# Attention and mixture-of-experts block: the product of value sum and mask flags on ScalarE instead of GpSimd

## The chip, the cores and the metric

One core of a Trainium2 chip runs the whole program as one launch. The metric is the device time of one execution in microseconds (us). Three executions of the kernel before were timed, and a further one was taken with the hardware profiler.

## What is computed

Two residual layers over 16 sequences of 512 tokens with 128 features, all in fp32. The first is an attention with a mask that is a little unusual, the second a mixture of eight experts in four groups.

```
x = x + attention(layernorm(x), W)
x = x + experts(layernorm(x), macro_w, micro_w, gate_w, up_w, down_w)

attention:  q, k, v = split(x @ W)
            scores = triu(q @ k.T / sqrt(1.0));  scores[scores == 0] = -9e15
            out = softmax(scores) @ v
experts:    one group of four by sigmoid(x @ macro_w), both of its experts weighted by
            sigmoid(x @ micro_w);  out = sum over them of w * down(silu(gate(x)) * up(x))
```

A row of scores whose entries are all masked gets equal weights of 1/512 over all tokens, so its output is the mean of all value rows of the sequence. The kernel treats that case apart: a flag per row (1/512 where everything is masked, 0 elsewhere) times the sum of all value rows is added to the residual.

## The kernel before

**Tiles.** A sequence ("batch" below) is four tiles of 128 tokens by 128 features. The attention part runs over 16 batches, the expert part over 67 slots of 128 tokens that were sorted by group through a scratch tensor in DRAM.

**Order.** Each engine has its own instruction list, written out by hand; nothing reorders it. The attention part is a software pipeline: `attention_steps` calls the `step(k)` of each engine for k from -3 to 17, and in step k an engine works on several batches at once (`live(k, late)` says whether batch k - late exists). Engines meet only through semaphores: `wait_ge` ahead of an instruction holds the whole engine at that point, with everything behind it in its list.

**GpSimd (POOL), step k.** `scatter(k-5)` sends four tiles of finished rows to DRAM by indirect DMA (L441); `deviations2(k-3)` raises the variance of the second layernorm to the power -1/2 (L437); `deviations1(k+2)` does it for the first (L433); steps 0 to 3 then have a part of the weight splitting, `lower_weights` (L492, L495); last is `residual(k-1)`: a multiply `resid = vtot * u512` over 128x512 (L461) and an add `resid += xres` of the same size (L465).

**ScalarE (ACT), step k.** Copies of q (L602) and z (L579) from PSUM, softmax exponentials (L558), the first normalisation (L597), `exp_logits(k-3)` for the router (L575), copies of the transposed probabilities (`copy_probsT`, L565), of the transposed inputs (L583, L569) and of the value sum (`copy_vtot`, L590). The step's last instruction is `copy_probsT(k-1, 3)`.

**VectorE (DVE), step k.** Masking (L684, L692), `scale_logits(k-3)` (L791; writes `slog`, waits for `deviations2(k-3)` of GpSimd), `find_masked(k-1)` (L701; the flags `u512`), `new_x(k-2)` (L763; reads `resid`), layernorm statistics and the router's small operations.

**TensorE (PE), step k.** Among others `transpose_x2(k-3)` (L1213), `transpose_probs` in four parts (L1193; the first two parts of batch k-1 at the end of step k, the last two in step k+1), `attend` (L1264, waits for the copy of z) and `scores` (L1181). The first part of `transpose_probs` waits for all four exponentials of its batch.

So one batch's last exponential stands behind an earlier batch's router exponential in ScalarE's list:

```
                if live(k, 3):
                    exp_logits(k - 3)
                if live(k, 1):
                    softmax_exp(k - 1, 3)
```

Of the kernel before, what the change touches and what calls it, by code (L numbers as in the profile page):

```python
# [9 lines left out]
ALU = mybir.AluOpType  # L10
ACT = mybir.ActivationFunctionType
AX = mybir.AxisListType

P = 128
# [28 lines left out]
def preln_attention_moe_kernel(nc, x_d, w_d, macro_d, micro_d, gate_d, up_d, down_d, out_d):  # L43
    B, S, D = x_d.shape
    NT = S // P
    T = B * S
    G, _, EPG = micro_d.shape
    F = gate_d.shape[2]
    EF = EPG * F
# [14 lines left out]
    R1 = 3  # L64
# [14 lines left out]
    with ctx:  # L79
        def sb(name, shape, dt=F32):  # L80
            return ctx.enter_context(nc.sbuf_tensor(name, shape, dt))

        def sem(name):
            return ctx.enter_context(nc.semaphore(name))
# [40 lines left out]
        vtot = [sb(f"vtot{r}", [P, D]) for r in range(R1)]  # L125
        u512 = [sb(f"u512_{r}", [P, NT]) for r in range(R1)]
        resid = [sb(f"resid{r}", [P, NT, D]) for r in range(R1)]
# [118 lines left out]
        vt_done = sem("vt_done")  # L246
        o_ready = sem("o_ready")
        masked_found = sem("masked_found")
        resid_step = sem("resid_step")
        x1_step = sem("x1_step")  # L250
        x2T_ready = sem("x2T_ready")
# [32 lines left out]
        out_sent = [sem(f"out_sent{r}") for r in range(R2)]  # L284

        N_CONST = 9
        LN1, MEAN1, RES, X1, LN2, PICK, WEIGHT, COUNT = 4, 5, 2, 6, 10, 7, 8, 2
        FIRST_TABLE = 14
        TABLE = 15

# [10 lines left out]
        def attention_steps(step):  # L301
            for k in STEPS:
                step(Turn(R1, 0, k))

        def live(k, late):
            return not isinstance(k.trip, int) or 0 <= k.off - late < B
# [88 lines left out]
        def _(pool):  # L395
# [58 lines left out]
                    scatter_tile(n, i)  # L454

            def residual(n):
                pool.wait_ge(masked_found, n.count(1, 1))
                pool.wait_ge(vt_done, n.count(1, 1))
                if n.has(R1):
                    pool.wait_ge(x1_step, (n - R1).count(X1, X1))  # L460
                nc.gpsimd.tensor_tensor(resid[n.buf][:, :, :], vtot[n.buf][:, None, :].to_broadcast([P, NT, D]),  # L461
                                        u512[n.buf][:, :, None].to_broadcast([P, NT, D]), ALU.mult).then_inc(resid_step, 1)
                pool.wait_ge(res_in[n.buf], n.round * 16 + 16)
                pool.wait_ge(resid_step, n.count(RES, 1))
                nc.gpsimd.tensor_tensor(resid[n.buf][:, :, :], resid[n.buf][:, :, :], xres[n.buf][:, :, :],  # L465
                                        ALU.add).then_inc(resid_step, 1)

            def step(k):
                if live(k, 5):
                    scatter(k - 5)  # L470
                if live(k, 3):
                    deviations2(k - 3)
                if live(k, -2):
                    deviations1(k + 2)
                if isinstance(k.trip, int) and k.off in range(G):
                    lower_weights(k.off)
                if live(k, 1):
                    residual(k - 1)
                if isinstance(k.trip, int) and k.off == 1:

                    nc.gpsimd.iota(tileat[:, :, :], pattern=[[REGION, G], [P, T // P]], base=0, channel_multiplier=0,
                                   allow_small_or_imprecise_dtypes=True)
                    nc.gpsimd.iota(tileend[:, :, :], pattern=[[REGION, G], [P, FIRST + G]], base=P, channel_multiplier=0,
                                   allow_small_or_imprecise_dtypes=True)
                    nc.gpsimd.iota(rowbase[:, :], pattern=[[P, REST]], base=0, channel_multiplier=0,
                                   allow_small_or_imprecise_dtypes=True)
                    nc.gpsimd.iota(slotno[:, :, :], pattern=[[0, G], [1, FIRST]], base=0, channel_multiplier=0,
                                   allow_small_or_imprecise_dtypes=True).then_inc(slots_numbered, 1)
# [56 lines left out]
        def _(act):  # L545
# [10 lines left out]
            def softmax_exp(n, i):  # L556
                act.wait_ge(s_masked, n.count(NT, i + 1))
                nc.scalar.activation(probs[n.buf][:, OFF[i]:OFF[i] + WIDTH[i]], negs[i % 2][:, 0:WIDTH[i]], ACT.Exp,  # L558
                                     bias=negmax[n.buf][:, i:i + 1], scale=-1.0,
                                     accum_out=psums[n.buf][:, i:i + 1]).then_inc(p_done, 1)  # L560

            def copy_probsT(n, m):
                act.wait_ge(pT_ready, n.count(NT, m + 1))
                w = S - m * P
                nc.scalar.activation(probsT[m][:, 0:w], ps_pt[m % 2][:, 0:w], ACT.Copy).then_inc(pT_done, 1)  # L565

            def copy_x2T(n):
                act.wait_ge(x2T_ready, n.count(1, 1))
                nc.scalar.activation(x2T[:, :], ps_tr[:, :], ACT.Copy).then_inc(x2T_done, 1)  # L569

            def exp_logits(n):
                act.wait_ge(log_scaled, n.count(1, 1))
                if n.has(1):
                    act.wait_ge(picked, (n - 1).count(PICK, 1))
                nc.scalar.activation(elog[:, :, :], slog[:, :, :], ACT.Exp, scale=-1.0).then_inc(exp_done, 1)  # L575

            def copy_zT(n):
                act.wait_ge(z_ready, n.count(1, 1))
                nc.scalar.activation(zT[:, :], ps_z[:, :], ACT.Copy).then_inc(z_done, 1)  # L579

            def copy_xT(n):
                act.wait_ge(xT_ready, n.count(1, 1))
                nc.scalar.activation(xnT[n.buf][:, :], ps_tr[:, :], ACT.Copy,  # L583
                                     accum_out=xsum[n.buf][:, :]).then_inc(xT_done, 1)

            def copy_vtot(n):
                act.wait_ge(vt_ready, n.count(1, 1))
                if n.has(R1):
                    act.wait_ge(resid_step, (n - R1).count(RES, 1))
                nc.scalar.activation(vtot[n.buf][:, :], ps_vtot, ACT.Copy).then_inc(vt_done, 1)  # L590

            def norm1(n, tiles):
                act.wait_ge(shift1, n.count(1, 1))
                if n.has(R1):
                    act.wait_ge(z_ready, (n - R1).count(1, 1))
                for i in tiles:
                    nc.scalar.activation(xn[n.buf][:, i, :], xin[n.buf][:, i, :], ACT.Identity,  # L597
                                         bias=norm1s[n.buf][:, i, 0:1], scale=norm1s[n.buf][:, i, 1:2]).then_inc(ln1_norm, 1)

            def copy_q(n):  # L600
                act.wait_ge(q_ready, n.count(1, 1))
                nc.scalar.activation(qT[n.buf][:, :], ps_o[:, :], ACT.Copy).then_inc(q_done, 1)  # L602

            def step(k):
                if live(k, 0):
                    copy_q(k)
                if live(k, 2):
                    copy_zT(k - 2)
                if live(k, 1):
                    softmax_exp(k - 1, 2)  # L610
                if live(k, -1):
                    norm1(k + 1, (0, 1))
# [4 lines that stand above are left out]
                if live(k, -1):  # L617
                    norm1(k + 1, (2, 3))
                if live(k, 1):
                    copy_probsT(k - 1, 0)  # L620
                    copy_probsT(k - 1, 1)
                if live(k, -1):
                    copy_xT(k + 1)
                if live(k, 0):
                    softmax_exp(k, 0)
                    copy_vtot(k)
                if live(k, 1):
                    copy_probsT(k - 1, 2)
                if live(k, 2):
                    copy_x2T(k - 2)  # L630
                if live(k, 0):
                    softmax_exp(k, 1)
                if live(k, 1):
                    copy_probsT(k - 1, 3)

            attention_steps(step)

# [30 lines left out]
        def _(dve):  # L668
# [28 lines left out]
            def find_masked(n):  # L697
                dve.wait_ge(s_masked, n.count(NT, NT))
                if n.has(R1):
                    dve.wait_ge(resid_step, (n - R1).count(RES, 1))  # L700
                nc.vector.tensor_scalar(u512[n.buf][:, :], negmax[n.buf][:, :], ALL_MASKED, 1.0 / S, ALU.is_gt,  # L701
                                        ALU.mult).then_inc(masked_found, 1)

# [718 lines left out]
```

## Time and profile before

| what | value |
|---|---|
| median of 3 timed runs | 416.21 us (415.92 to 416.3) |
| profiled execution: its own time | 417.78 us |
| profiled execution: span, first to last instruction | 415.7 us |
| attention part, all engines | to about 190 us of the span |
| busy: TensorE, VectorE | 378.5 us, 313.5 us |
| busy: GpSimd, ScalarE | 250.5 us, 226.4 us |
| mean granted TensorE clock | 0.948 of full speed |

The span is a little shorter than the execution's own time, and the profiled execution took 1.57 us more than the median of the timed ones. Busy time is an average over both parts; what a change in the attention part is worth has to be read from the steps of that part.

### The profile page before, as it was taken

The numbers are of one execution on the slowest core, as the hardware profiler recorded it, in microseconds if no ns is written. First come the engines' busy times: TensorE is split into PE (matmuls) and PEld (weight loads), VectorE is DVE, ScalarE is ACT, GpSimd is POOL, SyncE is SP. The second block draws the span as 40 slices with busy tenths as digits, with TensorE's granted clock in tenths as the row PEclk, the third lists the DMA queues.
The fourth block names the chain that finished last, engine by engine and source line by source line (L and its number), as shares of the span: only waits on it lengthen the run. The fifth ranks groups of instructions, "written<-read, shape, count | busy, mean of one in ns | idle before, by whom it ended". The sixth has DMA issues, their size and how long they took to land. (4 is left out here: it accounts for less than half of the span.)

```text
span 415.7 us, 9758 instructions
## 1 busy us (share of the span) xinstructions
PE 378.5 (91%) x2315; PEld 297.8 (72%) x2316; DVE 313.5 (75%) x1400; ACT 226.4 (54%) x577; POOL 250.5 (60%) x305
## 2 busy tenths in 40 slices
PE   5579989999999999886999999999999999999980
PEld 4346667777777777665678888878888787878860
DVE  3298989999999988876498877776767777776750
ACT  3357767778878888533645444445444444445420
POOL 5179757888888887765745845454545454454430
PEclk9969989999999999967699999999999999999985
DMA  9902112222232111020101211111111111111100
GB/s 231 312 15 65 51 34 71 80 91 91 83 98 88 60 54 36 28 69 29 48 26 54 64 51 54 41 54 39 47 51 60 52 39 48 39 48 35 39 19 6
DMA packets 36883, 25.96 MB, mean 62 GB/s; under 512 B 4711, under 2 KB 34792, under 8 KB 36848
## 3 DMA queue, kind: packets, MB, share of 16 engines
q1 hardware_dynamic: 31840, 16.69, 14.9%
q0 software_dynamic: 4192, 8.66, 6.0%
q10 hardware_dynamic: 816, 0.20, 0.3%
q8 instruction: 14, 0.23, 0.2%
q14 instruction: 21, 0.17, 0.1%
HBM read 16.40 MB, written 9.33 MB: 62 GB/s over the span
## 5 line engine op out<-in xcount | busy, mean ns | idle before, releaser
L512 POOL DMA_INDIRECT out_dram<-outb,rowin x67 | 67.9, 1014 | 96.0 <-DVE outb L1136 72.5
L1117 DVE TENSOR_TENSOR hl<-bank,hh 128x512 fp32r<-128x512 f32 x67 | 46.3, 691 | 49.0 <-ACT hh L659 48.8
L1380 PE MATMUL bank<-wds,hh 128*128 x268 | 73.0, 324 | 1.0 <-DVE outb L1136 1.0
L441 POOL DMA_INDIRECT sorted_rows<-row,place x64 | 62.9, 983 | 17.4 <-issue 16.0
L1329 PE MATMUL bank<-wguh,yh 128*128 x134 | 65.6, 490 | 0.0
L1125 DVE SCALAR_TENSOR_TENSOR hid<-act_g,rowin,bank 128x256 f32<-128x256 f32 x134 | 57.8, 472 | 2.1 <-PE bank L1331 2.0
L653 ACT ACTIVATE act_g<-bank 128x512 f32<-128x512 f32 x67 | 40.0, 598 | 34.6 <-PE bank L1331 34.6
L648 ACT ACTIVATE yh<-bank 128x128 fp32r<-128x128 f32 x67 | 18.5, 277 | 72.6 <-PE bank L1342 72.6
L1380 PEld LDWEIGHTS bank<-wds,hh 128*128 128x128 f32 x268 | 51.2, 191 | 4.2 <-issue 1.2
L1330 PE MATMUL bank<-wgul,yh 128*128 x134 | 54.0, 403 | 0.0
L1331 PE MATMUL bank<-wguh,yl 128*128 x134 | 54.0, 403 | 0.0
L1181 PE MATMUL bank<-xnT,qT 128*128 128x512 f32 (+3 forms) x128 | 47.1, 451 | 7.2 <-DVE negmax L692 6.8
L1201 PE MATMUL bank<-probsT,xn 128*128 128x512 f32 (+3 forms) x128 | 46.8, 448 | 0.3
L1382 PE MATMUL bank<-wds,hl 128*128 x201 | 45.1, 224 | 0.0
L1359 PE MATMUL bank<-ident,hid 128*128 128x128 f32 x268 | 42.4, 281 | 2.7 <-DVE hid L1125 1.6
L1359 PEld LDWEIGHTS bank<-ident,hid 128*128 128x128 f32 x268 | 29.1, 142 | 21.4 <-DVE hid L1125 14.0
L558 ACT ACTIVATE probs<-negs,negmax 128x512 f32<-128x512 f32 (+1 forms) x64 | 35.7, 558 | 13.3 <-DVE negmax L692 13.2
L659 ACT ACTIVATE hh<-bank 128x512 fp32r<-128x512 f32 x67 | 39.8, 594 | 4.5 <-PE bank L1359 3.9
L1382 PEld LDWEIGHTS bank<-wds,hl 128*128 128x128 f32 x201 | 38.7, 192 | 2.9
L565 ACT ACTIVATE probsT<-bank 128x512 f32<-128x512 f32 (+1 forms) x64 | 27.8, 435 | 21.0 <-PE bank L1193 19.6
L506 POOL TENSOR_SCALAR yn<-rowin 128x128 f32<-128x128 f32 x67 | 29.6, 442 | 5.5 <-DMA rowin<-sorted_rows 2.0
L684 DVE TENSOR_SCALAR zmask<-bank 128x512 f32<-128x512 f32 (+1 forms) x64 | 30.9, 482 | 2.4 <-PE bank L1183 1.4
(164 smaller groups left out, 858.4 us busy)
## 6 DMA issues: line engine op xcount, KB each, us to landing
rowin<-sorted_rows SPq DMA_DIRECT2D x67, 68.0 KB, 1.8
xin<-in_L_attn_x_dram SPq DMA_DIRECT2D x16, 256.0 KB, 2.7
xres<-in_L_attn_x_dram SPq DMA_DIRECT2D x16, 256.0 KB
out_dram<-outb,rowin POOLq DMA_INDIRECT x67, 2.3
wgu<-in_L_ffn_gate_w_dram SPq DMA_DIRECT2D x4, 256.0 KB, 6.3
wgu<-in_L_ffn_up_w_dram SPq DMA_DIRECT2D x4, 256.0 KB, 6.0
wd<-in_L_ffn_down_w_dram SPq DMA_DIRECT2D x4, 256.0 KB, 6.2
sorted_rows<-row,place POOLq DMA_INDIRECT x64
```

The source lines that it names most:

```text
L441: nc.gpsimd.indirect_dma_start(out=scratch, out_offset=bass.IndirectOffsetOnAxis(ap=place[n.buf][:, i:i + 1], axis=0), in_=row[n.buf][:, i ...
L512: nc.gpsimd.indirect_dma_start(out=out_d.rearrange("b s d -> (b s) d"), out_offset=bass.IndirectOffsetOnAxis(ap=rowin[s.buf][:, TOKEN:TOKE ...
L1117: nc.vector.tensor_tensor(hl[n.buf % 2][:, :], ps_ht[:, :], hh[n.buf % 2][:, :].bitcast(F32), ALU.subtract).then_inc(hl_done, 1)
L1125: nc.vector.scalar_tensor_tensor(out=hid[s.buf % 2][:, e * F:(e + 1) * F], in0=act_g[s.buf % 2][:, e * F:(e + 1) * F], scalar=rowin[s.buf] ...
L1181: nc.tensor.matmul(ps_s[i % 2][:, 0:WIDTH[i]], qT[n.buf][:, i * P:(i + 1) * P], xnT[n.buf][:, i * P:S], start=True, stop=False)
L1201: mm = nc.tensor.matmul(ps_z[:, 0:(j + 1) * P], xn[n.buf][:, j, :], probsT[m][:, 0:(j + 1) * P], start=m == 0, stop=m == NT - 1)
L1329: nc.tensor.matmul(out, hi, whi, start=start, stop=False)
L1330: nc.tensor.matmul(out, hi, wlo, start=False, stop=False)
L1331: return nc.tensor.matmul(out, lo, whi, start=False, stop=stop)
L1359: last = nc.tensor.transpose(ps_ht[:, c * P:(c + 1) * P], hid[n.buf % 2][:, c * P:(c + 1) * P], ident[:, :])
L1380: last = nc.tensor.matmul(ps_out[:, 0:2 * D], hi, wdc, start=c == 0, stop=c == NC - 1)
L1382: nc.tensor.matmul(ps_out[:, 0:D], lo, wdc[:, 0, :], start=False, stop=False)
```

## The change

The multiply leaves GpSimd. Instead ScalarE gets a new function `weigh_masked`, which makes the same product as four activations of 128x128, one per tile, with the flag of each row as the activation's scale. It stands at the end of ScalarE's step, behind `copy_probsT(k-1, 3)`. A new semaphore `masked_rows` counts the four; GpSimd's `residual` waits for all four of its batch and then only adds. Waits that guarded `vtot` and `u512` against reuse now wait for `masked_rows` of three batches earlier.

```
-        LN1, MEAN1, RES, X1, LN2, PICK, WEIGHT, COUNT = 4, 5, 2, 6, 10, 7, 8, 2
+        LN1, MEAN1, RES, X1, LN2, PICK, WEIGHT, COUNT = 4, 5, 1, 6, 10, 7, 8, 2
...
             def residual(n):
-                pool.wait_ge(masked_found, n.count(1, 1))
-                pool.wait_ge(vt_done, n.count(1, 1))
-                if n.has(R1):
-                    pool.wait_ge(x1_step, (n - R1).count(X1, X1))
-                nc.gpsimd.tensor_tensor(resid[n.buf][:, :, :], vtot[n.buf][:, None, :].to_broadcast([P, NT, D]),
-                                        u512[n.buf][:, :, None].to_broadcast([P, NT, D]), ALU.mult).then_inc(resid_step, 1)
                 pool.wait_ge(res_in[n.buf], n.round * 16 + 16)
-                pool.wait_ge(resid_step, n.count(RES, 1))
+                pool.wait_ge(masked_rows, n.count(NT, NT))
                 nc.gpsimd.tensor_tensor(resid[n.buf][:, :, :], resid[n.buf][:, :, :], xres[n.buf][:, :, :],
                                         ALU.add).then_inc(resid_step, 1)
...
+            def weigh_masked(n):
+                act.wait_ge(masked_found, n.count(1, 1))
+                act.wait_ge(vt_done, n.count(1, 1))
+                if n.has(R1):
+                    act.wait_ge(x1_step, (n - R1).count(X1, X1))
+                for i in range(NT):
+                    nc.scalar.activation(resid[n.buf][:, i, :], vtot[n.buf][:, :], ACT.Copy,
+                                         scale=u512[n.buf][:, i:i + 1]).then_inc(masked_rows, 1)
...
                 if live(k, 1):
                     copy_probsT(k - 1, 3)
+                    weigh_masked(k - 1)
```

ScalarE's list, from the last copies of one step to the router exponential of the next. Before:

```order
L558 ACTIVATE probs,psums<-negs,negmax 128x384
L565 ACTIVATE probsT<-bank 128x128
L602 ACTIVATE qT<-bank 128x512
L579 ACTIVATE zT<-bank 128x512
L558 ACTIVATE probs,psums<-negs,negmax 128x256
L597 ACTIVATE xn<-xin,norm1s 128x128 x2
L575 ACTIVATE elog<-slog 128x48
```

After (line numbers of the changed kernel):

```order
L553 ACTIVATE probs,psums<-negs,negmax 128x384
L560 ACTIVATE probsT<-bank 128x128
L593 ACTIVATE resid<-vtot,u_1 128x128 x4
L606 ACTIVATE qT<-bank 128x512
L574 ACTIVATE zT<-bank 128x512
L553 ACTIVATE probs,psums<-negs,negmax 128x256
L601 ACTIVATE xn<-xin,norm1s 128x128 x2
L570 ACTIVATE elog<-slog 128x48
```

The four new activations stand between the copy of the fourth part of `probsT` and the copies of q and z. GpSimd's list over a little more than one step, before:

```order
L461 TENSOR_TENSOR resid<-vtot,u_0 128x512
L465 TENSOR_TENSOR resid<-resid,xres 128x512
L441 DMA sorted_rows<-row,place 33664x136 x4
L437 TENSOR_TENSOR row<-row,halfneg 128x4
L433 TENSOR_TENSOR norm1s<-vareps,halfneg 128x4
L461 TENSOR_TENSOR resid<-vtot,u_1 128x512
```

After:

```order
L460 TENSOR_TENSOR resid<-resid,xres 128x512
L442 DMA sorted_rows<-row,place 33664x136 x4
L438 TENSOR_TENSOR row<-row,halfneg 128x4
L434 TENSOR_TENSOR norm1s<-vareps,halfneg 128x4
L460 TENSOR_TENSOR resid<-resid,xres 128x512
```

The multiply is gone from it; the add, the four scatters and both power operations keep their order, and the add is now the instruction that waits for ScalarE.

## Rows read from the trace of the kernel before

**Rows 1.** The profile page, busy time of TensorE over the span.

```profile
PE 378.5 (91%) x2315; PEld 297.8 (72%) x2316; DVE 313.5 (75%) x1400; ACT 226.4 (54%) x577; POOL 250.5 (60%) x305
```

**Rows 2.** Windows: stretch, length; busy PE, PEld, DVE, ACT, POOL; clock, DMA share, GB/s.

```profile
110.00:120.00 10.00, 10.00 (x65) 7.29 (x64) 9.47 (x63) 8.17 (x26) 8.49 (x9) 1.00 0.26 82
```

**Rows 3.** Timeline of TensorE: start, duration (us), line, operation, tiles, [idle before <-releaser].

```profile
120.36 0.61 PE L1193 MATMUL bank<-ident,probs 128*128 128x128 f32 x4
...
126.20 0.31 PE L1193 MATMUL bank<-ident,probs 128*128 128x128 f32 x1
...
128.19 1.16 PE L1264 MATMUL bank<-wqkv,zT 128*128 128x128 f32 x8
...
130.10 0.60 PE L1193 MATMUL bank<-ident,probs 128*128 128x128 f32 x4
```

**Rows 4.** Timeline of VectorE, two consecutive steps.

```profile
119.05 0.21 DVE L791 TENSOR_TENSOR slog<-bank,row 128x48 f32<-128x48 f32 x1 [0.34 <-issue]
...
128.79 0.21 DVE L791 TENSOR_TENSOR slog<-bank,row 128x48 f32<-128x48 f32 x1 [0.33 <-issue]
```

**Rows 5.** Timeline of GpSimd, the same stretch.

```profile
120.16 1.04 POOL L461 TENSOR_TENSOR resid<-vtot,u 128x512 f32<-128x512 f32 x1 [0.22 <-DVE u L701]
121.35 1.28 POOL L465 TENSOR_TENSOR resid<-resid,xres 128x512 f32<-128x512 f32 x1
122.79 1.06 POOL L441 DMA_INDIRECT sorted_rows<-row,place  x1 [0.17 <-issue]
...
127.66 1.04 POOL L437 TENSOR_TENSOR row<-row,halfneg 128x4 f32<-128x4 f32 x1
```

**Rows 6.** Timeline of ScalarE, the same stretch.

```profile
119.56 0.23 ACT L575 ACTIVATE elog<-slog 128x48 f32<-128x48 f32 x1
119.69 0.39 ACT L558 ACTIVATE probs<-negs,negmax 128x128 f32<-128x128 f32 x1
...
120.08 0.86 ACT L597 ACTIVATE xn<-xin,norm1s 128x128 f32<-128x128 f32 x2
...
126.55 0.28 ACT L565 ACTIVATE probsT<-bank 128x128 f32<-128x128 f32 x1
126.72 0.59 ACT L602 ACTIVATE qT<-bank 128x512 f32<-128x512 f32 x1
127.54 0.60 ACT L579 ACTIVATE zT<-bank 128x512 f32<-128x512 f32 x1 [0.22 <-PE bank L1201]
```

**Rows 7.** Timeline of ScalarE and VectorE in the first batches.

```profile
45.27 0.26 ACT L565 ACTIVATE probsT<-bank 128x128 f32<-128x128 f32 x1
...
56.84 0.28 ACT L565 ACTIVATE probsT<-bank 128x128 f32<-128x128 f32 x1 [0.21 <-PE bank L1193]
...
46.98 0.21 DVE L791 TENSOR_TENSOR slog<-bank,row 128x48 f32<-128x48 f32 x1
```

**Rows 8.** Timeline of TensorE, VectorE and ScalarE in the last batches.

```profile
181.57 1.70 PE L1193 MATMUL bank<-ident,probs 128*128 128x128 f32 x7
...
186.31 0.31 PE L1193 MATMUL bank<-ident,probs 128*128 128x128 f32 x1
...
189.41 0.21 DVE L791 TENSOR_TENSOR slog<-bank,row 128x48 f32<-128x48 f32 x1 [1.57 <-POOL row L437]
...
189.65 0.24 ACT L575 ACTIVATE elog<-slog 128x48 f32<-128x48 f32 x1 [1.33 <-DVE slog L791]
```

**Rows 9.** Timeline of TensorE, two starts after idle time.

```profile
23.25 1.19 PE L1181 MATMUL bank<-xnT,qT 128*128 128x256 f32 x2 [6.82 <-DVE negmax L692]
...
178.03 1.85 PE L1225 MATMUL bank<-wcent,x2T 128*128 128x12 f32 x8 [1.92 <-DVE posm L672]
```

**Rows 10.** Windows of TensorE alone: stretch, length, busy, granted clock, DMA share, GB/s.

```profile
26.00:28.00 2.00, 1.85 (x6) 0.61 0.01 4
...
178.00:180.00 2.00, 1.97 (x9) 0.50 0.14 33
...
184.00:186.00 2.00, 2.00 (x9) 0.86 0.40 104
```

More of the change, by code:

```diff
@@ L248, in preln_attention_moe_kernel @@
         masked_found = sem("masked_found")
+        masked_rows = sem("masked_rows")
         resid_step = sem("resid_step")
@@ L588, in copy_vtot @@
                 if n.has(R1):
-                    act.wait_ge(resid_step, (n - R1).count(RES, 1))
+                    act.wait_ge(masked_rows, (n - R1).count(NT, NT))
                 nc.scalar.activation(vtot[n.buf][:, :], ps_vtot, ACT.Copy).then_inc(vt_done, 1)
+            def weigh_masked(n):
[6 more added lines that the diff above has]
+                                         scale=u512[n.buf][:, i:i + 1]).then_inc(masked_rows, 1)
             def norm1(n, tiles):
@@ L699, in find_masked @@
                 if n.has(R1):
-                    dve.wait_ge(resid_step, (n - R1).count(RES, 1))
+                    dve.wait_ge(masked_rows, (n - R1).count(NT, NT))
                 nc.vector.tensor_scalar(u512[n.buf][:, :], negmax[n.buf][:, :], ALL_MASKED, 1.0 / S, ALU.is_gt,
```

## The prediction

> **What bounds the kernel now.** I read the page first: TensorE is busy 378.5 us of the span, far ahead of the others [rows 1]. The windows show that in the middle of the attention part it has no idle time at all, at full clock, while VectorE is busy 9.47 of 10 us, GpSimd 8.49 and ScalarE 8.17 [rows 2]. Then the timelines. Router scaling (`slog`) starts at 119.05 and 128.79, so a step takes 9.74 us [rows 4]; the transposes of the next batch's probabilities start at 120.36 and 130.10, the same pace [rows 3]. TensorE sets it, but two others are close. VectorE's `slog` starts after 0.33 us of idle, put down to issue, and GpSimd's second power operation ended at 127.66 + 1.04 = 128.70, 0.09 before [rows 4, 5]: GpSimd's list is the wait that ends last there. And `attend` follows ScalarE's copy of z (127.54 + 0.60 = 128.14) by 0.05 us [rows 3, 6]. So neither GpSimd nor that place of ScalarE's list can be delayed for nothing.
>
> **What the change removes.** GpSimd loses the multiply, 1.04 us, and the 0.15 us to the next start: 121.35 - 120.16 = 1.19 us of each step [rows 5]. Its other work of a step stays: the add, four scatters and the power operation take from 121.35 to 128.70, 7.35 us [rows 5].
>
> **What it adds.** Four activations of 128x128 from SBUF with one per-row operand. The trace has no such instruction; the nearest rows bound it. A 128x128 copy without a per-row operand takes 0.28 us, a 128x128 exponential with one (its bias) 0.39, and two normalisations with two (bias and scale) 0.86 together; elog runs 0.23 us, yet the next starts 0.13 after it, so consecutive ones overlap by 0.10 and a normalisation takes (0.86 + 0.10) / 2 = 0.48 [rows 6]. Four take at least 3 x 0.18 + 0.28 = 0.82 and at most 3 x 0.38 + 0.48 = 1.62; I take the exponential's, which has the same number of per-row operands: 3 x 0.29 + 0.39 = 1.26 us. The Trainium skill ("ScalarE: Activation LUTs", What ACT_TABLE_LOAD costs) prices one at 186 ns + 0.833 ns per element + 93 ns for the pointer operand, less 93 of overlap: by it the four would be an estimated 1.27 us.
>
> **What it moves: the add's release.** This is the large term. Before, GpSimd began `residual` when `find_masked` was done, at 120.16 [rows 5]. Now the add waits for activations that stand behind the copy of the fourth transpose, which starts at 126.55 [rows 6]. The first begins 0.17 later, as q's copy does now (126.72), and the fourth ends at 126.55 + 0.17 + 1.26 = 127.98; the add could start at 128.07 (0.09 for the hand-over, as above), not 121.35. Behind the add wait the four scatters, the second power operation and the first. The power operation would end 7.35 us later, at 135.42, and `slog`, which needs it, would start at 135.51 instead of 128.79. Behind `slog` waits ScalarE's router exponential, behind that the last softmax exponential, for which TensorE's first transposes of that batch wait, and the fourth transposes of that batch lead to the next product. So it is a ring that goes round once per step, and it sets a new pace:
>
> - `slog` to the router exponential where ScalarE waits: 189.65 - 189.41 = 0.24 [rows 8]
> - to TensorE's first transposes: 120.36 - 119.56 = 0.80 [rows 3, 6]
> - on to the copy of the fourth part, TensorE without a gap: 126.55 - 120.36 = 6.19 [rows 3, 6]
> - the four activations done: 0.17 + 1.26 = 1.43, and hand-over 0.09
> - add, scatters, power: 7.35, and hand-over 0.09 [rows 4, 5]
>
> Sum 16.19 us, against 9.74 now. The 1.19 us that GpSimd saves are in it already, and lost.
>
> **How many rounds.** The ring runs through the scatters from the round that ends with `slog` of batch 2. First batches: the copy at 45.27 [rows 7] comes later because batch 0's activations push the z copy; in the middle of the trace that copy has 0.22 us of idle and 0.10 overlap in front [rows 6], so 1.26 - 0.09 less 0.32 = 0.85 later. Then 45.27 + 0.85 + 1.43 + 0.09 + 1.28 (add) + 1.04 + 0.09 = 50.05 for `slog` of batch 0 (46.98 before [rows 7]). From it to the next copy took 56.84 - 46.98 = 9.86; with 1.43 + 0.09 + 1.28 + 1.04 + 0.09 that is 13.79 and puts `slog` of batch 1 at 63.84. Then twelve rounds of 16.19, and a last one in which TensorE has fewer matmuls: 186.31 - 181.57 = 4.74 [rows 8] instead of 126.20 - 120.36 = 5.84 [rows 3], so 15.09. `slog` of batch 14 comes at 63.84 + 194.3 + 15.1 = 273.2, not at 189.41 [rows 8]: 83.8 us later. What follows it, the expert part, keeps its length.
>
> **The clock.** In this ring TensorE stands still each round: `attend` starts at about 129.0 (q's copy after the activations, then z), the scores end 1.9 us after it (130.10 - 128.19 [rows 3]), and the transposes wait until 135.51 + 0.24 + 0.80 = 136.55: 5.6 us. The trace shows what follows idle time. After 6.82 us idle TensorE restarted at 23.25 and got the full clock only in the window 26 to 28 (0.61 of full on average, so from about 27.6): 4.3 us at half, 1.2 GHz. After 1.92 us idle it restarted at 178.03 at half and rose in 184 to 186 (0.86, from about 184.6): 6.5 us [rows 9, 10]. At half clock the matmuls of the ring take twice as long, so a round loses half of that time: 2.15 to 3.25, I take 2.7 us, twelve times (the last round's rows hold their own slow stretch): 32.4 us. The Trainium skill ("TensorE: Matmul & The Clock Gate", HAM oscillation) says that a wait which comes back in every tile can put the clock down in every tile, so that each restarts slow; by that rule the loss recurs, as in this term, and both rows above agree with it.
>
> **Sum.** 83.8 + 32.4 = 116.2 us. On the profiled execution's 417.78 that is 534.0; on the median, 1.57 lower, 416.21 + 116.2 = **532 us**. The activations' bounds (0.82, 1.62) move it by -6 and +5, the clock's by -7 and +7: 519 to 545 for this case.
>
> **Rivals.**
> - *The ring without the clock loss*: the clock holds over 5.6 us of idle. Against it, a fall after 1.92 us [rows 9, 10]; for it, that a rise inside other work would cost the ring less. 416.2 + 83.8 = 500 us.
> - *The clock never recovers inside the ring*: 6.19 doubles, 12 x 6.2 = 74 us: 574. Speaks for it the 6.5 us row; against it that TensorE works 6 us and more without a gap once it restarts.
> - *Only ScalarE's list counts*: GpSimd's wait is hidden somewhere that I overlooked, and only z's copy and `attend` come 0.85 us later in each of some 15 steps, with TensorE gapless behind: 429 us. It decides if `slog` can go without the power operation of the round; the 0.09 us between them speaks against it [rows 4, 5].
> - *Faster*: GpSimd's list is what `slog` waits for now (0.33 us per step), and the multiply's 1.19 us exceed that. If the products were ready when GpSimd came to the add, about 12 x 0.33 = 4 us would go: 412. It decides only if ScalarE ends them before 120.16; rows 6 put the instruction ahead of them at 126.55. The Trainium skill ("GPSIMD Engine Reference", Engine selection) advises against GpSimd for elementwise work, which would make this the outcome; rows 5 and 6 speak against it here, since the add that follows stays on GpSimd.
> - *No change at all*: needs both delays to be hidden; no row shows a cover.
>
> **Chances.** Ring with clock loss 0.64, ring without 0.17, clock low throughout 0.07, ScalarE alone 0.07, faster 0.03, no change 0.02. The range reaches from the ring without clock loss at its cheapest activations (494, rounded to 492) to a little above the likeliest case's upper end (555). A measurement of this kernel tells about 0.2% from no change: faster 0.03, same 0.02, slower 0.95.
>
> **What would show it.** Right: the add on GpSimd with a long idle before it, released by `resid` of ScalarE; steps of 16 to 19 us between `slog` rows, each with a long wait for the power operation; TensorE idle 5 to 6 us per step ahead of the first transposes, waiting for probs, and a granted clock of 0.5 after it; expert part unchanged in length. Wrong: steps near 10 us with the add released early, or `slog` not waiting for GpSimd. A wrong size would come from activations outside 0.82 to 1.62 us, or from the clock.

## The result and the profile after

The change makes the kernel slower: 523.55 us (median of 4 runs, 522.96 to 524.4) against 416.06 for the kernel before on the same chip (median of 4, 415.55 to 416.3). The ratio is 1.2587 with a 95% interval of 1.2565 to 1.2609. The forecast was 532, with 492 to 555 as its range. The profiled execution took 522.96 us, with a span of 521.1; before it was 417.78 with 415.7.

Three lines of the page answer to [rows 1]: the busy time of each engine, then two of the costliest groups (line of the changed kernel, operation, count | busy us, mean ns | idle time ahead of it and what ended most of it).

```profile
PE 403.7 (77%) x2315; PEld 311.7 (60%) x2316; DVE 320.9 (62%) x1400; ACT 243.9 (47%) x641; POOL 232.7 (45%) x289
...
L1198 PE MATMUL bank<-ident,probs 128*128 128x128 f32 x160 | 38.7, 357 | 63.6 <-ACT probs L553 63.6
L460 POOL TENSOR_TENSOR resid<-resid,xres 128x512 f32<-128x512 f32 x16 | 20.3, 1267 | 143.1 <-ACT resid L593 143.1
```

GpSimd did lose its 16 multiplies; its busy time fell by 250.5 - 232.7 = 17.8 us. But it now stands 143.1 us ahead of its 16 adds, released by ScalarE's products. TensorE, which was bound by its own work, waits 63.6 us ahead of the transposes of the probabilities, and it is busy 25 us longer with the same 2315 matmuls, so they ran at a lower clock (the mean granted clock is 0.896 of full, against 0.948).

GpSimd's timeline answers to [rows 5]; two rounds of it (start, duration, line, operation, [idle before <- releaser]):

```profile
127.85 1.27 POOL L460 TENSOR_TENSOR resid<-resid,xres 128x512 f32<-128x512 f32 x1 [9.78 <-ACT resid L593]
129.29 1.04 POOL L442 DMA_INDIRECT sorted_rows<-row,place  x1 [0.17 <-DVE wtop L858]
...
134.13 1.05 POOL L438 TENSOR_TENSOR row<-row,halfneg 128x4 f32<-128x4 f32 x1
145.44 1.27 POOL L460 TENSOR_TENSOR resid<-resid,xres 128x512 f32<-128x512 f32 x1 [9.28 <-ACT resid L593]
```

The list of a round is the old one without the multiply. It does nothing for 9.78 us, and then everything in it is late. VectorE's router scaling answers to [rows 4], two consecutive rounds:

```profile
135.26 0.21 DVE L796 TENSOR_TENSOR slog<-bank,row 128x48 f32<-128x48 f32 x1 [6.12 <-issue]
...
152.87 0.21 DVE L796 TENSOR_TENSOR slog<-bank,row 128x48 f32<-128x48 f32 x1 [6.13 <-POOL row L438]
```

The power operation on `row` ends at 134.13 + 1.05 = 135.18, and `slog` starts 0.08 later. The first row names "issue" and the second the power operation; the place is the same, so the first is to be read like the second. These rounds are 17.61 us apart, where a step took 9.74. On ScalarE, answering to [rows 6]:

```profile
126.27 0.28 ACT L560 ACTIVATE probsT<-bank 128x128 f32<-128x128 f32 x1
126.44 1.26 ACT L593 ACTIVATE resid<-vtot,u 128x128 f32<-128x128 f32 x4
127.61 0.58 ACT L606 ACTIVATE qT<-bank 128x512 f32<-128x512 f32 x1
...
135.51 0.24 ACT L570 ACTIVATE elog<-slog 128x48 f32<-128x48 f32 x1 [5.58 <-DVE slog L796]
```

The four activations take 1.26 us, and the add follows 0.15 after the last. On TensorE, answering to [rows 3]:

```profile
128.73 1.16 PE L1269 MATMUL bank<-wqkv,zT 128*128 128x128 f32 x8 [0.71 <-ACT zT L574]
...
136.19 1.11 PE L1198 MATMUL bank<-ident,probs 128*128 128x128 f32 x4 [5.38 <-ACT probs L553]
```

It stands still for 5.38 us in this round. The four transposes behind that take 1.11 us where they took 0.61. The windows of TensorE over two restarts, answering to [rows 10] (stretch, length, busy, granted clock, DMA share, GB/s):

```profile
134.00:136.00 2.00, 0.00 (x0) 0.95 0.10 35
136.00:138.00 2.00, 1.81 (x6) 0.50 0.00 1
138.00:140.00 2.00, 2.00 (x10) 0.70 0.43 130
...
154.00:156.00 2.00, 2.00 (x7) 0.50 0.17 47
156.00:158.00 2.00, 2.00 (x10) 0.50 0.31 92
158.00:160.00 2.00, 2.00 (x5) 0.58 0.00 0
```

After each idle stretch the matmuls run at 0.50, the 1.2 GHz level. The restart at 136.19 has 0.70 in the window 138 to 140, so 0.4 of it at full: it rose at about 139.2, after 3.0 us. The one at 153.79 has 0.58 in 158 to 160, so it rose at about 159.7, after 5.9 us.

### The profile page after: what moved, and what is told of

Read it like the earlier page. It is cut to its first block and busy times, and to the rows that moved or that the text cites. A ratio compares the mean times of both kernels' runs of the same rounds, so it can differ in the third digit from the quotient of the medians.

```text
span 521.1 us, 9806 instructions
## 1 busy us (share of the span) xinstructions
PE 403.7 (77%) x2315; PEld 311.7 (60%) x2316; DVE 320.9 (62%) x1400; ACT 243.9 (47%) x641; POOL 232.7 (45%) x289
## 5 line engine op out<-in xcount | busy, mean ns | idle before, releaser
L1198 PE MATMUL bank<-ident,probs 128*128 128x128 f32 x160 | 38.7, 357 | 63.6 <-ACT probs L553 63.6
L460 POOL TENSOR_TENSOR resid<-resid,xres 128x512 f32<-128x512 f32 x16 | 20.3, 1267 | 143.1 <-ACT resid L593 143.1
L1198 PEld LDWEIGHTS bank<-ident,probs 128*128 128x128 f32 x160 | 26.3, 185 | 84.5 <-ACT probs L553 71.4
L1186 PE MATMUL bank<-xnT,qT 128*128 128x512 f32 (+3 forms) x128 | 54.4, 512 | 6.6 <-DVE negmax L697 6.1
L796 DVE TENSOR_TENSOR slog<-bank,row 128x48 f32<-128x48 f32 x16 | 3.3, 207 | 86.9 <-issue 70.5
L1206 PE MATMUL bank<-probsT,xn 128*128 128x512 f32 (+3 forms) x128 | 51.7, 487 | 0.5 <-ACT probsT L560 0.2
```

The costliest lines, as they stand in the source:

```text
L1186: nc.tensor.matmul(ps_s[i % 2][:, 0:WIDTH[i]], qT[n.buf][:, i * P:(i + 1) * P], xnT[n.buf][:, i * P:S], start=True, stop=False)
L1198: last = nc.tensor.transpose(ps_pt[m % 2][:, i * P:(i + 1) * P], probs[n.buf][:, at:at + P], ident[:, :])
L1206: mm = nc.tensor.matmul(ps_z[:, 0:(j + 1) * P], xn[n.buf][:, j, :], probsT[m][:, 0:(j + 1) * P], start=m == 0, stop=m == NT - 1)
```

## The experiments

All are timed against the kernel before on the same chip. They ask in turn: is it the place of the wait or the price of the activations; how much is the clock; can the ring be opened with the activations kept; and what then remains.

**The wait without the activations.** The kernel before, its multiply on GpSimd, and one wait more: ahead of the multiply, for the fourth copy of the transposed probabilities, behind which the change puts its activations.

```
             def residual(n):
                 pool.wait_ge(masked_found, n.count(1, 1))
                 pool.wait_ge(vt_done, n.count(1, 1))
+                pool.wait_ge(pT_done, n.count(NT, NT))
```

> The kernel before, with one wait more and nothing else: GpSimd's residual (multiply and add as before) also waits until ScalarE has copied the fourth transpose of its batch. No activation is added, no multiply taken away. Ring theory (the place of the wait sets the pace, not what the product costs): 0.24 + 0.68 + 6.19 + 0.28 (the copy) + 0.09 + 1.19 (multiply) + 7.41 = 16.1 us per round at full clock, and the clock loss as in the changed kernel, so about the changed kernel's time: 518 to 527 us. Rival (the four activations are what costs): within 1% of 416 us.

It took 524.37 us (523.59 to 524.7) against 415.45; ratio 1.2603 [1.2551, 1.2655]. GpSimd's timeline:

```profile
124.76 1.04 POOL L462 TENSOR_TENSOR resid<-vtot,u 128x512 f32<-128x512 f32 x1 [9.54 <-ACT probsT L566]
125.95 1.28 POOL L466 TENSOR_TENSOR resid<-resid,xres 128x512 f32<-128x512 f32 x1
```

One line without any change of work gives the whole slowdown. In this ring the multiply of GpSimd, 125.95 - 124.76 = 1.19 us to the add's start, stands where the change has its activations. So the cause is where GpSimd waits, not that ScalarE makes the product.

**TensorE kept at work while it waits.** The changed kernel, with matmuls of the identity, whose results nobody reads, ahead of the transposes in twelve steps. Each of the 22 multiplications in a step is two matmuls in the trace.

```
                 if live(k, 0):
                     scores(k, 0)
+                if 5 <= k.off <= 16:
+                    keep_clock(22)
                 if live(k, 1):
                     transpose_probs(k - 1, 0)
```

> The changed kernel; in steps 5 to 16 TensorE multiplies the identity 22 times (about 4.8 us at full clock) into a free part of PSUM while it waits ahead of the first transposes. Ring theory with a clock loss of about 2 us a round: the granted clock stays at full, rounds shrink from 18.2 to 16.1 us, total 495 to 503 us. Rival (the excess over 16.1 us is not the clock's): total stays within 1% of 523 us.

It took 502.03 us (501.23 to 502.82) against 415.45; ratio 1.2078 [1.2027, 1.2129]. TensorE's timeline, a window of all engines (busy PE, PEld, DVE, ACT, POOL; clock, DMA share, GB/s), and VectorE's timeline:

```profile
124.12 5.13 PE L1160 MATMUL bank<-ident 128*128 128x128 f32 x44
129.67 0.66 PE L1198 MATMUL bank<-ident,probs 128*128 128x128 f32 x4 [0.42 <-ACT probs L553]
```

```profile
120.00:140.00 20.00, 18.16 (x131) 14.88 (x130) 12.48 (x74) 12.45 (x38) 9.53 (x9) 1.00 0.14 43
```

```profile
63.96 0.21 DVE L796 TENSOR_TENSOR slog<-bank,row 128x48 f32<-128x48 f32 x1 [0.70 <-issue]
...
128.75 0.21 DVE L796 TENSOR_TENSOR slog<-bank,row 128x48 f32<-128x48 f32 x1 [6.13 <-issue]
...
144.90 0.21 DVE L796 TENSOR_TENSOR slog<-bank,row 128x48 f32<-128x48 f32 x1 [6.12 <-POOL row L438]
...
257.38 0.21 DVE L796 TENSOR_TENSOR slog<-bank,row 128x48 f32<-128x48 f32 x1 [3.78 <-issue]
```

With the clock held at full, the round is 16.15 us, and from the second to the eleventh it stays within 16.14 to 16.18; the first is 16.33, as in the change, and the twelfth 15.54. More work on TensorE made the kernel 523.55 - 502.03 = 21.5 us faster (20.9 when each is counted from its own kernel before): this is what the clock costs in the change, or a little less than all of it, since in the last round the added matmuls ran past the wait (to 261.9) and it took 17.60 us against 16.00. What is left, 502.03 - 415.45 = 86.6 us, is the ring.

**The add behind the power operation.** The changed kernel; GpSimd does the add a step later, behind the power operation that router scaling needs, and so off the ring. ScalarE's list stays.

```
                 if live(k, 3):
                     deviations2(k - 3)
+                if live(k, 2):
+                    residual(k - 2)
                 if live(k, -2):
                     deviations1(k + 2)
                 ...
-                if live(k, 1):
-                    residual(k - 1)
```

> The changed kernel with GpSimd's add of a batch moved one step on, behind the second power operation, so that scatters and power operation no longer stand behind the wait; the four activations stay where the change put them. Ring theory: the ring is cut, what is left is ScalarE's 1.2 us ahead of the copies of q and z, 0.85 us a step on TensorE: 425 to 433 us. Rival (the add's lateness hurts by itself, through the new rows that read it, or the activations cost more than their place): over 450 us.

It took 426.99 us (426.84 to 428.7); ratio 1.0281 [1.0237, 1.0326]. TensorE's timeline has one wait left, for the copy of z, which the activations push back in ScalarE's list:

```profile
125.95 1.16 PE L1269 MATMUL bank<-wqkv,zT 128*128 128x128 f32 x8 [0.71 <-ACT zT L574]
```

The step is 10.55 us: 0.82 more than 9.73, where the rival "only ScalarE's list counts" had worked out 0.85 and 429 us in all. That rival was a true cost, hidden under a larger one.

**The add behind the power operation, the activations split.** In addition ScalarE does two of its activations behind the first copy of the transposes and two ahead of the copy of the value sum, so that none stands ahead of z. (`weigh_masked` gets its tiles as a second argument.)

```
                     copy_probsT(k - 1, 0)
+                    weigh_masked(k - 1, (0, 1))
                     copy_probsT(k - 1, 1)
                 ...
+                if live(k, 1):
+                    weigh_masked(k - 1, (2, 3))
+                if live(k, 0):
                     copy_vtot(k)
                 ...
                     copy_probsT(k - 1, 3)
-                    weigh_masked(k - 1)
```

> As the one before it, and ScalarE's four activations are placed where it idles: two behind the copy of the first transpose, two ahead of the copy of the value sum. If the place alone costs: TensorE sets the pace again, 9.7 us a step, and the total is that of the kernel before, 411 to 418 us. Rival (1.26 us of ScalarE work cost their length wherever they stand): 425 to 433 us.

It took 415.79 us (12 runs, 415.23 to 416.96) against 415.45 (17 runs); ratio 1.0009 [0.9988, 1.003]. The slowdown is gone with all four activations still on ScalarE. But the step was 9.97 us, not 9.73. VectorE's and GpSimd's timelines show why:

```profile
127.04 1.18 DVE L742 TENSOR_SCALAR vareps<-meanvar 128x4 f32<-128x4 f32 x1
```

```profile
126.93 1.26 POOL L460 TENSOR_TENSOR resid<-resid,xres 128x512 f32<-128x512 f32 x1
```

`vareps`, four elements a partition, took 0.15 us in the steps of the kernel before. Here it starts 0.11 after the add, takes 1.18, and ends 0.03 after it: VectorE is held until GpSimd is done. The Trainium skill ("SBUF — State Buffer", Who interferes with whom) says that VectorE and GpSimd share a pair of ports as an exclusive lock, and that an instruction which needs it while the other engine holds it stands still to the end; this row agrees, with about 1.03 us lost.

**The activations early.** The changed kernel with the activations directly behind the last softmax exponential; GpSimd's order is the change's.

```
                     softmax_exp(k - 1, 3)
+                    weigh_masked(k - 1)
                 ...
                     copy_probsT(k - 1, 3)
-                    weigh_masked(k - 1)
```

> The changed kernel with only the place of the four activations moved: directly behind the last softmax exponential of their batch, about 6.3 us earlier in ScalarE's list; GpSimd's order as in the change. Ring theory: the ring is now slog, 1.2 us to the end of the exponential, 1.26 us of activations, 7.4 us of GpSimd: about 9.9 us, and the first normalisation behind them holds TensorE's transposes of x up by about 0.7 us a step: 420 to 432 us. Rival (activations on ScalarE are what costs, wherever they stand): no better than 500 us.

It took 425.46 us (424.32 to 425.97) against 415.36; ratio 1.0232 [1.0203, 1.0262]. GpSimd's timeline, and two of TensorE's waits between 110 and 140 (us in total, times, longest; PEld is its weight load, PE the matmul):

```profile
127.10 1.28 POOL L460 TENSOR_TENSOR resid<-resid,xres 128x512 f32<-128x512 f32 x1 [2.09 <-ACT resid L593]
```

```profile
PEld bank L1241 <- ACT xn L601: 2.9, 3, 1.0
...
PE bank L1241 <- ACT xn L601: 1.6, 3, 0.5
```

GpSimd's wait falls from 9.78 to 2.09 us and about 98 of the 107 us are gone, though GpSimd's own order is untouched. Steps are 10.48 us, and TensorE now waits for the normalised input that the activations push back: 1.0 us with its weight load, 0.5 with the matmul.

**The add behind both power operations, and the add among the scatters.** Two tries to take the add off `vareps`, both on top of the split version.

```
-                if live(k, 2):
-                    residual(k - 2)
                 if live(k, -2):
                     deviations1(k + 2)
+                if live(k, 2):
+                    residual(k - 2)
```

> The split placement of the activations, and GpSimd's add behind both power operations instead of between them. In the run with the add between them a small VectorE operation (vareps) took 1.18 us instead of 0.15 while the add ran, and steps were 9.97 us instead of 9.73. If it is the overlap with the add that stretches it: vareps is back at 0.15 us, steps at 9.7 us, total 411 to 415 us. Rival (vareps is long for another reason, or the add now holds up the new rows): 415 to 420 us.

```
-                    scatter(k - 5)
-                if live(k, 3):
-                    deviations2(k - 3)
+                    scatter_ready(k - 5)
+                    for i in range(NT - 1):
+                        scatter_tile(k - 5, i)
                 if live(k, 2):
                     residual(k - 2)
+                if live(k, 5):
+                    scatter_tile(k - 5, NT - 1)
+                if live(k, 3):
+                    deviations2(k - 3)
```

> As the one before it, but GpSimd's add stands between the third and the fourth scatter of the step. If the overlap with the add stretches single VectorE operations: two others (the note of the tokens, the epsilon on the top score) are stretched by up to 0.4 us instead of vareps, steps 9.7 to 9.8 us, total 411 to 416 us. Rival (no such overlap effect): the same as the add between the power operations, 415 to 417 us.

Both missed; the first fell into its rival's range, the second above both of its ranges. The first took 419.1 us (418.34 to 421.06), ratio to 415.36 1.0099 [1.0072, 1.0125]; the second 419.44 (418.86 to 420.37), ratio 1.0096 [1.0073, 1.0119]. `vareps` is short again in both, but the add holds another operation. VectorE's and GpSimd's timelines of the first:

```profile
130.50 1.25 DVE L804 TENSOR_SCALAR elog<-elog 128x48 f32<-128x48 f32 x1
```

```profile
130.43 1.27 POOL L460 TENSOR_TENSOR resid<-resid,xres 128x512 f32<-128x512 f32 x1
```

And of the second:

```profile
125.20 1.18 DVE L834 TENSOR_TENSOR pick<-rank,toprank 128x16 f16<-128x16 f32 x1
```

```profile
125.09 1.27 POOL L460 TENSOR_TENSOR resid<-resid,xres 128x512 f32<-128x512 f32 x1 [0.93 <-ACT resid L597]
```

Steps are 10.08 and 10.10 us. Of the two operations held, `elog` has one input in SBUF and `pick` two; each is bound to the end of the add. The hold moved, it did not go.

**VectorE's order cleared around the add, and its control.** The split version with two of VectorE's steps moved, to clear the operations beside the add; and the same two moves in the kernel before.

```
                     position_of_pick(k - 4)
+                if live(k, -2):
+                    variance1(k + 2)
                 ...
-                if live(k, -2):
-                    variance1(k + 2)
                 ...
-                if live(k, 4):
-                    weight_factor(k - 4)
                 ...
                     count_batch(k - 4)
+                    weight_factor(k - 4)
                     weights(k - 4)
```

> The run that equalled the kernel before (activations split, add between the power operations), and on VectorE two small operations moved out of the add's way: vareps ahead of it, wtop behind the router scaling. In every run with a moved add, one VectorE operation that fell into the add was held until the add ended. If that is what cost the 9.97 us steps: no operation is held before slog, slog comes about 1 us sooner, TensorE sets 9.73 us again, total 411.5 to 414.5 us, better than both kernels. Rival (another operation is held in its place, as in the two runs before): 415 to 419 us.

> The kernel before with the same two moves on VectorE and nothing else, as a control. TensorE sets the pace and the GpSimd operations meet no such VectorE operation there, so nothing is gained: 414 to 417 us. Rival (the new VectorE order is better by itself): 411 to 414 us.

The first took 415.33 us (12 runs, 411.87 to 417.03) against 415.53 (23 runs); ratio 0.9983 [0.9956, 1.001]. VectorE's timeline and a window of all engines:

```profile
125.88 0.16 DVE L742 TENSOR_SCALAR vareps<-meanvar 128x4 f32<-128x4 f32 x1
...
127.74 0.21 DVE L799 TENSOR_TENSOR slog<-bank,row 128x48 f32<-128x48 f32 x1
...
128.33 0.26 DVE L861 TENSOR_TENSOR wtop<-wrec,top 128x4 f32<-128x4 f32 x1
```

```profile
120.00:130.00 10.00, 10.00 (x68) 7.46 (x67) 9.63 (x62) 9.33 (x28) 7.45 (x8) 1.00 0.27 86
```

Ahead of `slog` the hold is gone, the step is 9.73 us, and TensorE has no gap. Behind `slog` a little of it is left: `wtop` ends 0.03 after the add (127.30 to 128.56 on GpSimd) and takes 0.26 us instead of 0.15. So the step came as expected and the gain in time did not: 411.5 to 414.5 was missed (three of the twelve runs, 411.87 to 412.74, reached it), and the run is not told apart from the kernel before. In the profiled executions the start takes the gain: `slog` of batch 0 came at 49.90 us against 47.29 in the split version, and at batch 14 the shorter steps had only just made that good (188.01 against 188.24). Why it started later stays open. The control took 417.75 (12 runs, 414.39 to 419.31), ratio 1.0043 [1.0014, 1.0071], with steps of 9.83 us: by themselves the two moves make the kernel before a little slower, 0.75 us above the range expected. So in the orders that were run, moving the multiply to ScalarE is at best free. No version beats the kernel before, and in none is the steady step shorter than its 9.73 us, at which TensorE has no gap. That no other order could shorten it is not shown: the split version reads 9.98 of 10 us busy in the same window, with a step of 9.97.

## Why the prediction was right, and which term was off

**The ring was right.** From `slog` to the router exponential 135.51 - 135.26 = 0.25 us (0.24 forecast); to the transposes 136.19 - 135.51 = 0.68 (0.80); from there to the fourth copy at full clock, in the run with the clock held, 135.91 - 129.67 = 6.24 (6.19); from the fourth copy to the add 127.85 - 126.27 = 1.58 (1.52), with 1.26 for the activations as taken between the bounds 0.82 and 1.62; from the add to `slog` 135.26 - 127.85 = 7.41 (7.35 + 0.09). With the clock held, the round was 16.15 us against the sum of 16.19. No piece is off by more than 0.12 us, but that the sum fits to 0.04 is partly luck: the short piece of 0.68 makes up for two that were longer than forecast. The fourth copy in the run with the clock held, on ScalarE:

```profile
135.91 0.28 ACT L560 ACTIVATE probsT<-bank 128x128 f32<-128x128 f32 x1
```

That the cause is the place of the wait is shown from two sides: one wait added to the kernel before makes all of the slowdown, and moving the add off the ring, or the activations forward in ScalarE's list, takes nearly all of it away.

**The start came out right by two errors that cancel.** `slog` of batch 1 came at 63.90 us against 63.84. But the fourth copy of batch 0 came at 47.80 where 45.27 + 0.85 = 46.12 was forecast, so batch 0's `slog` was 1.7 late (51.71 against 50.05); and from it to the next fourth copy, at 59.98, it took 8.27 us where 9.86 had been taken over from the kernel before. Neither error was looked into, and that they cancel is luck.

**The step that was mis-sized is the clock's term.** It was put at 2.7 us a round, 32.4 in all. The first and the last row of the twelve rounds, from batch 1 to batch 13, and batch 14 behind them, on VectorE in the changed kernel:

```profile
63.90 0.21 DVE L796 TENSOR_TENSOR slog<-bank,row 128x48 f32<-128x48 f32 x1 [1.05 <-issue]
...
280.52 0.21 DVE L796 TENSOR_TENSOR slog<-bank,row 128x48 f32<-128x48 f32 x1 [4.25 <-issue]
...
296.52 0.21 DVE L796 TENSOR_TENSOR slog<-bank,row 128x48 f32<-128x48 f32 x1 [8.13 <-POOL row L438]
```

Twelve rounds took 280.52 - 63.90 = 216.6 us where 12 x (16.19 + 2.7) = 226.7 was forecast. In the run with the clock held the same twelve took 257.38 - 63.96 = 193.4, so 23.2 us are the clock's; by the totals of the two kernels it is 21.5. The mechanism, restarts at half clock that come back, was right. Two things in the size were not. The slow stretch had been taken as 5.4 us, the middle of the two restarts read in [rows 9, 10]; the eleven in these rounds ran 2.9 to 6.1 us, 4.4 on average, so 23.2 / 11 = 2.1 us a round in place of 2.7. Round by round the loss is about half the slow stretch, as the forecast had it: the three rounds behind the first are 1.67, 2.96 and 1.95 us over 16.15, with slow stretches of 3.4, 6.1 and 4.1. And they were eleven, not twelve: in the first round TensorE waited only 0.31 us ahead of its transposes and kept its clock, and that round took 80.23 - 63.90 = 16.33. The Trainium skill ("TensorE: Matmul & The Clock Gate", HAM oscillation) says that a wait in every tile can bring the clock down in every tile; the trace agrees, with 0.50 after each of the idle stretches from the second round on.

**Two smaller terms.** The last round was 16.00 us against 15.09, with a slow stretch of 4.5 us in it; the rows that were taken for it [rows 8] hold one of about 3.0 (181.57 to 184.6), and half of the difference is 0.75 of the 0.9. And the part behind batch 14's `slog`, said to keep its length, took 521.1 - 296.52 = 224.6 us against 415.7 - 189.41 = 226.3. Most of that lies in the first 10 us of batch 15, where the two kernels stand at different clocks. The windows of the kernel before, and of the changed one, counted from the same place (`slog` of batch 15 at 200.33 and 307.43):

```profile
200.00:202.00 2.00, 1.74 (x5) 0.50 0.10 35
202.00:204.00 2.00, 2.00 (x9) 0.50 0.10 35
204.00:206.00 2.00, 2.00 (x11) 0.74 0.22 74
```

```profile
307.00:309.00 2.00, 1.65 (x10) 1.00 0.10 35
309.00:311.00 2.00, 1.35 (x7) 1.00 0.10 35
311.00:313.00 2.00, 1.82 (x14) 1.00 0.20 70
```

From there to a matmul of `carry` with `ones` that the program makes once (L1314 before, L1319 after; at 217.38 and at 323.41) it is 17.05 us before and 15.98 after, 1.1 of the 1.7 us. This was read from the traces and not tried by a run; the other 0.6 stays open. The balance: +83.8 + 32.4 = 116.2 was forecast for the profiled execution and +105.2 came (522.96 - 417.78): the twelve rounds -10.1, the last round +0.9, the part behind -1.7.

**The rivals.** *The ring without the clock loss* (500 us) did not happen in the change, but the run with the clock held shows it at 502. *Only ScalarE's list counts* (429) is what remains when the add leaves the ring (427). *The clock never recovers*, *faster* and *no change at all* fell. The condition given for *faster*, that the products are ready before GpSimd comes to the add, was tried by putting the activations forward: GpSimd still waited 2.09 us and ScalarE's list delayed TensorE's input. In the split versions the add had its products in time, a step later, and nothing was gained either (415.79 and 415.33). The Trainium skill ("GPSIMD Engine Reference", Engine selection) advises against GpSimd for elementwise work; taking the multiply off it brought nothing here in any order that was run, and the best of them equals the kernel before.

## What to carry to other kernels

When work moves from one engine to another, ask first where the result stands in the new engine's list, and what is queued behind the instruction that will wait for it; here 1.19 us saved on GpSimd turned into 107 us lost because four scatters and a power operation stood behind one late add. Follow the queue until it comes back to the producer: if it closes a ring, the pace is the sum round the ring, and each idle stretch in it may cost TensorE's clock as well (here 5.4 us of idle cost about 2.1 us more). Where an add or a multiply must stay on GpSimd, choose its place by what VectorE does in that microsecond too.

## What the runs showed of the hardware that was not expected

A 128x512 add of 1.26 us on GpSimd held four different small operations of VectorE to its end, as it was moved from one to the next: `vareps` (128x4) 1.18 us instead of 0.15, `elog` (128x48) 1.25 instead of 0.19, `pick` (128x16) 1.18 instead of 0.14, and in the change itself `wtop` (128x4) 1.15 instead of 0.15 (at 127.99), where it is not in the ring. In the steady steps of the kernel before, where the same add lies elsewhere, all four were short.

After idle stretches of nearly the same length (5.4 to 5.6 us a round, 3.4 in the last) TensorE's slow stretch was not one length: in the eleven rounds and the last one, in order, 3.4, 6.1, 4.1, 3.0, 5.9, 3.9, 3.0, 5.9, 3.9, 2.9, 5.8 and 4.5 us, worked out from the windows as above. The lengths come back about every three rounds, so the length of the wait alone does not set what a restart costs; what does was not tested.
